# Layer 0 of all batches ahead of layer 1 as one sequence of 32 units

**Profiler page.** The page is one execution under the profiler, slowest core; times in us unless marked ns, Lnnn a source line. Parts: engine busy times, 40 slices in busy tenths (PEclk is TensorE's granted clock), DMA queues, the critical chain, the costliest instruction groups (busy, mean ns, idle before and its releaser), DMA issues.

```text
span 3326.7 us, 41727 instructions
## 1 busy us (share of the span) xinstructions
PE 2882.8 (87%) x12388; PEld 1712.0 (51%) x12388; DVE 2270.0 (68%) x3919; ACT 1215.4 (37%) x2228; POOL 359.4 (11%) x252
## 2 busy tenths in 40 slices
PE   4799997789799998778889999768979999977987
PEld 3677762222477775222257777322337777622224
DVE  3798857686378874668638885668835888566862
ACT  0233324256223332416513333333642333242561
POOL 3895000100000000020000000002000000001000
PEclk7899997689889998768989999777988999977898
DMA  7000003311000002223010000321201000033210
GB/s 235 13 3 6 0 3 87 64 36 21 24 13 6 3 1 62 44 48 55 1 33 7 6 0 1 73 56 31 49 1 33 7 6 0 3 87 64 35 21 26
DMA packets 89636, 105.26 MB, mean 32 GB/s; under 512 B 13862, under 2 KB 78187, under 8 KB 89136
## 3 DMA queue, kind: packets, MB, share of 16 engines
q1 hardware_dynamic: 88944, 102.52, 13.3%
q0 software_dynamic: 512, 0.53, 0.1%
HBM read 79.00 MB, written 23.47 MB: 31 GB/s over the span
## 4 chain that ended last, share of the span: by engine, by line
PE 59%; DVE 19%; issue 11%; SPq 4%; DMA 3%; ACT 2%; DVEq 0%; POOL 0%; ACTq 0%; POOLq 0%
DVE nmp L1133 8%; PE ps L816 4%; PE ps L582 3%; PE ps L583 3%; PE ps L611 3%; PE ps L568 3%; PE ps L614 3%; PE ps L615 3%; PE ps L599 3%; PE ps L613 3%; PE ps L612 3%; PE ps L602 3%; PE ps L601 3%; PE ps L603 3%; PE ps L600 3%
## 5 line engine op out<-in xcount | busy, mean ns | idle before, releaser
L896 ACT ACTIVATE pt<-ps 128x512 f32<-128x512 f32 x1088 | 564.7, 605 | 322.3 <-PE ps L754 321.6
L1133 DVE TENSOR_REDUCE nmp<-ps 128x1 f32<-128x401 f32 x1024 | 508.6, 566 | 106.8 <-PE ps L724 104.1
L724 PE MATMUL ps<-ks,qs 96*128 96x401 bf16 (+1 forms) x1280 | 458.3, 415 | 122.2 <-DMA qs<-scr_q 71.0
L840 ACT ACTIVATE pt<-ps 128x512 f32<-128x512 f32 x416 | 248.6, 598 | 854.8 <-PE ps L603 795.2
L754 PE MATMUL ps<-qs,ks 104*128 104x512 bf16 x1088 | 403.2, 418 | 31.2 <-DVE qs L1142 21.8
L1017 DVE TENSOR_TENSOR acc<-acc,pt 128x512 f32<-128x512 f32 x384 | 275.1, 716 | 211.1 <-ACT ph L841 201.9
L773 PE MATMUL ps<-pt,vg 128*32 128x512 f32 x2176 | 319.6, 654 | 42.8 <-DVE on L1150 38.2
L724 PEld LDWEIGHTS ps<-ks,qs 96*128 96x128 bf16 x1280 | 132.0, 105 | 368.2 <-DVE nmp L1133 134.8
L1019 DVE TENSOR_TENSOR pl<-pt,ph 128x512 fp32r<-128x512 f32 x416 | 301.2, 724 | 0.0
L754 PEld LDWEIGHTS ps<-qs,ks 104*128 104x128 bf16 x1088 | 104.1, 102 | 372.2 <-ACT pt L896 208.6
L990 DVE TENSOR_REDUCE nmp<-ps 128x1 f32<-128x402 f32 x512 | 271.2, 567 | 9.2 <-PE ps L583 4.5
(11 more groups left out here) (209 smaller groups left out, 4257.2 us busy)
## 6 DMA issues: line engine op xcount, KB each, us to landing
scr_kx<-stk SPq DMA_DIRECT2D x8, 1201.5 KB, 5.1
ks<-scr_kx SPq DMA_DIRECT2D x96, 100.1 KB, 3.4
ks<-scr_kx SPq DMA_DIRECT2D x96, 100.0 KB, 5.1
abuf<-scr_a SPq DMA_DIRECT2D x34, 256.0 KB, 2.6
ks<-scr_k SPq DMA_DIRECT2D x96, 64.0 KB, 3.1
qs<-scr_q SPq DMA_DIRECT2D x96, 64.0 KB, 2.9
qs<-scr_qx SPq DMA_DIRECT2D x96, 64.0 KB, 2.9
cn<-in_ctx SPq DMA_DIRECT2D x5, 1152.0 KB
```

The costliest lines, as they stand in the source:

```text
L724: pe.matmul(bank(4 + n % 4, kn), qs[p][0:MROW, i, span(P * q, P)], ks[p][0:MROW, i, span(k0, kn)], start=True, stop=True).then_inc(s["w1_f ...
L896: sc.activation(pt[:, n % 8, :], ps[:, score_bank(unit, n), :], ACT.Exp, scale=DH1 ** -0.5) \
L1133: dve.tensor_reduce(dst, ps[:, 4 + n % 4, 0:m], AX.X, ALU.max, negate=True) \
```

**Old kernel.**

| what | value |
|---|---|
| time, median of 3 | 3324.2 us (3319.49 to 3324.72) |
| profiled execution, its own time | 3328.48 us |
| span of its profile | 3326.7 us |
| TensorE matmul busy | 2882.8 us (87%) |
| VectorE busy | 2270.0 us (68%) |
| ScalarE busy | 1215.4 us (37%) |
| GpSimd busy | 359.4 us (11%) |
| granted TensorE clock, mean | 0.885 |
| chain that ended last | PE 59%, DVE 19%, issue 11%, SPq 4%, DMA 3%, ACT 2% |

**Reference program.**

```python
# B = 4, x (4, 512, 256), context (4, 1601, 192)
def layer0(x, context):                      # 8 heads of 256
    Q, K, V = heads(x @ Wq), heads(context @ Wk), heads(context @ Wv)
    attn = softmax(where(mask, Q @ K.T / sqrt(256), -inf))
    out = merge(attn @ V) @ Wo + x
    return layernorm(out) * gamma + beta
def linear(x, w, b): return x @ fake_quant_int8(w).T + b
def cross_attn(x, ctx, qw, kw, vw, ow, ob):  # 16 heads of 16
    attn = softmax(heads(linear(x, qw)) @ heads(linear(ctx, kw)).T * 16 ** -0.5)
    return linear(merge(attn @ heads(linear(ctx, vw))), ow, ob)
def layer1(x, context):
    n = ln1(x); x = cross_attn(n, n, ...1) + x
    x = cross_attn(ln2(x), context, ...2) + x
    hidden, gate = split(linear(ln3(x), ff1_w, ff1_b))     # 1024 each
    return linear(hidden * gelu(gate), ff2_w, ff2_b) + x
```

**Modification.** Layer 0 of all four batches is done first. The context's values and keys for layer 1 are projected there and go to DRAM with the layer-0 result. Layer 1 is then one unrolled sequence of 32 units: 16 self units, then 16 cross units. Every unit but the first has its maxima taken under the unit before, across batches too. Norms, projections, output projections and feed-forward ("side work") have fixed places among the tiles and share one PSUM bank; batches 0 and 1 are normalised and projected ahead of the first unit, and the feed-forward of batch 3 comes behind the last one. The sums of four units go through DRAM to be spread over partitions, one reciprocal is taken of all of them, and GpSimd multiplies. The core of the diff:

```diff
+NS = NB * NG
+NU = 2 * NS
+def is_cross(u):
+    return u >= NS
+def tiles_of(u):
+    return KT if is_cross(u) else QT
+def chunks_of(u):
+    return G * QT * (4 if is_cross(u) else 1)
+def batch_of(u):
+    return u % NS // NG
...
+def chunk_goal(u, k):
+    n = chunks_of(u + 1)
+    return min(n, -(-n * (k + 1) // (tiles_of(u) - 1)))
+SCORE_BANKS, VALUE_BANK, CHUNK_BANKS, SIDE_BANK = (0, 1, 2), 3, (4, 5, 6), 7
+SCORE_DEPTH, CHUNK_DEPTH = len(SCORE_BANKS), len(CHUNK_BANKS)
+KSLOTS, QSLOTS = 10, 3
...
+BEFORE, BEHIND = -100, 10 ** 6
+SELF_AT = {2: 0, 3: 12}
+CROSS_AT = {0: 25, 1: 42, 2: 60, 3: 74}
+FF_AT = {0: 124, 1: 176, 2: 228}
+NORM_PARTS = 4
+PLACE = {}
+for b in range(NB):
+    p = SELF_AT.get(b)
+    for name, d in (("a.t0", 10), ("a.t1", 11), ("a.q0", 12), ("a.q1", 14), ("a.k0", 16), ("a.k1", 18),
+                    ("a.v0", 20), ("a.v1", 21)):
+        PLACE[b, name] = BEFORE if p is None else p + d
+    p = CROSS_AT[b]
+    for name, d in (("b.o0", 0), ("b.o1", 2), ("b.t0", 9), ("b.t1", 10), ("b.x0", 11), ("b.x1", 13)):
+        PLACE[b, name] = p + d
+    p = FF_AT.get(b)
+    for name, d in ([("c.o0", 0), ("c.o1", 2), ("c.t0", 8), ("c.t1", 9)] + [(f"c.g{c}", 10 + c) for c in range(FC)] +
+                    [(f"c.h{c}", 19 + 2 * c) for c in range(FC)] + [("c.y0", 36), ("c.y1", 39)]):
...
+DEN_AT, REC_AT, MULT_AT = {}, {}, {}
+for a in range(2 * NB - 1):
+    p = GRP0[NG * (a + 1)]
+    DEN_AT[a], REC_AT[a], MULT_AT[a] = (p + 1, p + 3, p + 5) if a >= NB - 1 else (p + 1, p + 5, p + 8)
...
+                    sp.wait_ge(s["k_lo"], b * LOOP_TILES + 4 * i + 4)
+                    settle(sp)
+                    dst = stack_kx.rearrange("b (i g) h r d n -> (b i) (g h) r d n", i=2)[bass.ds(b * 2 + i, 1)] \
+                                  .rearrange("o h r d n -> (o h) r d n")
+                    for r0, rn, s0, sn in KRUNS:
+                        for r in range(rn):
+                            sp.dma_start(dst[:, r0 + r], stk[i][:, s0 + r % sn, :]).then_inc(s["kx_stored"], 16)
...
+            layer0_batch(0, True)
+            with sp.Fori(1, NB) as b:
+                layer0_batch(b, False)
+            sp.wait_ge(s["o0_done"], NB)
+            sp.wait_ge(s["ctx_hi"], 3 * (NB + 1))
+            sp.wait_ge(s["ctx_lo"], 2 * (NB + 1))
+            sp.wait_ge(s["ctx_mask"], NB + 1)
+            sp.wait_ge(s["keys_ready"], 3 * (NB + 1))
+            sp.wait_ge(s["kx_stored"], NB * KX_BATCH + 16)
...
+            sp.sem_inc(s["b_open"], 1)
+            for b in range(NB):
+                sp.dma_start(xres[b][:], residual[b]).then_inc(s[f"xr_back{b}"], 16)
...
+            def denominators(a):
+                sp.wait_ge(s["pv_free"], NG * (a + 1))
+                sp.dma_start(den_d[a], on[a % 2][DH1::2 * DH1, :, :].rearrange("h g n -> h (g n)")) \
+                  .then_inc(s["den_stored"], 16)
+                sp.wait_ge(s["den_stored"], 16 * (a + 1))
+                sp.dma_start(den[:], den_d[a].rearrange("h (p n) -> (h p) n", n=G * NG * NQ // P)) \
+                  .then_inc(s["den_loaded"], 16)
+            def reciprocals(a):
+                sp.wait_ge(s["rec1_done"], a + 1)
+                sp.dma_start(rden_d[a].rearrange("h (p n) -> (h p) n", n=G * NG * NQ // P), rdn[:]) \
+                  .then_inc(s["rden_stored"], 16)
+                sp.wait_ge(s["rden_stored"], 16 * (a + 1))
+                for h in range(G):
+                    sp.dma_start(rB[span(2 * DH1 * h, 2 * DH1), :, :].rearrange("p g n -> p (g n)"),
+                                 rden_d[a][h:h + 1, :].to_broadcast((2 * DH1, NG * NQ))).then_inc(s["rb_loaded"], 16)
...
+            def normalise(a):
+                pool.wait_ge(s["rb_loaded"], 16 * G * (a + 1))
+                pool.tensor_tensor(on[a % 2][:], on[a % 2][:], rB[:], ALU.mult).then_inc(s["on_ready"], 1)
...
+            def unit(u):
+                following = u + 1 < NU
+                sent, nk = 0, tiles_of(u)
+                for k in range(nk):
+                    goal = chunk_goal(u, k) if following else 0
                     for i in range(G):
...
+                        n = G * (GRP0[u] + k) + i
+                        if k == 0 and i % 2 == 0:
+                            pe.wait_ge(s["m1_rows"], 2 * u + 1 + i // 2)
+                        if n >= SCORE_DEPTH:
+                            pe.wait_ge(s["exp1_done"], n - SCORE_DEPTH + 1)
+                        pe.matmul(bank(SCORE_BANKS[n % SCORE_DEPTH]), ks[0:NSTK, key_slot(u, i), span(P * k, P)],
+                                  qs[0:NSTK, u % QSLOTS, i, :], start=True, stop=True).then_inc(s["qk1_done"], 1)
+                        upto = sent + -(-(goal - sent) // (G - i))
+                        for m in range(sent, upto):
+                            chunk(u + 1, m)
+                        sent = upto
+                    if following and k == nk - 1:
+                        max_rows1(u + 1)
+                    if k:
+                        values1(u, k - 1)
+                    now = first_place(u) + k
+                    for key in side_at(now):
+                        side(key)
+                    for b in range(NB):
+                        for half in range(2):
+                            if PLACE[b, f"c.y{half}"] + 1 == now:
+                                ff_output((b, f"c.y{half}"), 1)
+                values1(u, nk - 1)
+            pe.wait_ge(s["b_open"], 1)
+            for key in side_at(BEFORE):
+                side(key)
...
+            def values_out(u):
+                a = u // NG
+                if a >= 2:
+                    b, st = (a - 2) % NB, "bc"[(a - 2) // NB]
+                    for half in range(2):
+                        sc.wait_ge(s["side_full"], SIDE_INDEX[b, f"{st}.o{half}"] + 1)
+                sc.wait_ge(s["pv1_done"], GRP0[u + 1])
+                sc.activation(on[a % 2][:, u % NG, :], ps[:, VALUE_BANK, :], ACT.Copy).then_inc(s["pv_free"], 1)
...
+            def unit(u):
+                for k in range(tiles_of(u)):
+                    now = first_place(u) + k
+                    for i in range(G):
+                        n = G * now + i
+                        sc.wait_ge(s["qk1_done"], n + 1)
+                        if i == 0 and now >= 2:
+                            sc.wait_ge(s["pv1_done"], now - 1)
+                        sc.activation(pe1[:, n % 8, :], ps[:, SCORE_BANKS[n % SCORE_DEPTH], :], ACT.Exp, scale=DH1 ** -0.5) \
                           .then_inc(s["exp1_done"], 1)
...
+                    if k == 0 and u:
+                        values_out(u - 1)
+                    if k == tiles_of(u) - 1 and u + 1 < NU:
+                        max_rows1(u + 1)
+                    for key in side_at(now):
+                        side(key)
+                    for key in SPLITS:
+                        if PLACE[key] + 1 == now:
+                            middle(key)
+                    for b in range(NB):
+                        if PLACE[b, f"c.g{FC - 1}"] + 1 == now:
+                            gelu(b, 0)
+                            gelu(b, 1)
...
+                dve.wait_ge(s["kx_stored"], b * KX_BATCH + 16)
+                dve.wait_ge(s["ctx_hi"], b * 3 + 3)
+                dve.wait_ge(s["ctx_mask"], b + 1)
+                settle(dve)
...
+            def maxima1(u):
+                dve.wait_ge(s["c_free"], CH0[u + 1])
+                if u:
+                    dve.wait_ge(s["m1_full"], u)
+                if is_cross(u):
+                    then(dve.tensor_reduce(nm[:], nmp[:], AX.X, ALU.min))
+                m = nm[:].rearrange("p (i q) -> p q i", i=G).unsqueeze(3)
+                then(dve.tensor_copy(m2[:, :, :, 0:1], m))
+                dve.tensor_tensor(m2[:, :, :, 1:2], m, m2[:, :, :, 0:1], ALU.subtract).then_inc(s["m1_ready"], 1)
...
+            def unit(u):
+                sent = 0
+                for k in range(tiles_of(u)):
+                    if u + 1 < NU:
+                        goal = chunk_goal(u, k)
+                        for n in range(sent, goal):
+                            chunk_maximum1(u + 1, n)
+                        if sent < goal == chunks_of(u + 1):
+                            maxima1(u + 1)
+                        sent = goal
+                    side(first_place(u) + k)
+            dve.wait_ge(s["b_open"], 1)
+            for b in range(2):
+                for part in range(NORM_PARTS + 1):
+                    first_norm(b, part)
+                for part in range(NORM_PARTS):
+                    norm(b, "a", part)
+                rest((b, "a.q0"))
+                rest((b, "a.q1"))
+                low((b, "a.q0"))
+                rest((b, "a.k0"))
+                low((b, "a.q1"))
+                rest((b, "a.k1"))
+                low((b, "a.k0"))
+                low((b, "a.k1"))
+            for n in range(chunks_of(0)):
+                chunk_maximum1(0, n)
+            maxima1(0)
+            for u in range(NU):
+                unit(u)
```

(191 more changed lines are left out.)

997 lines of the change are left out of this document (533 added, 464 removed).

**Outcome.** Change in run time: -9.0%.

The changed kernel takes 3026.57 us (median of 4 runs, 3026.12 to 3030.11) against 3324.46 us: a ratio of 0.9105, 95% interval 0.9088 to 0.9123, faster by 298 us. Its profiled execution has a span of 3025.0 us and a mean granted clock of 0.946, where it was 0.885.

The account below looks back on a forecast made before the run. VectorE was taken to bound layer 1's units, with ScalarE's exponentials fitting underneath. 1,745 us ahead plus about 1,195 us of layer 1 gave near 2,940 us, raised to 2,980 us for in-order engines, between 2,880 and 3,110 us.

Parts of the forecast that it names:

- Work between attentions waits in turn and can be hidden: Between layer 1's attentions engines wait in turn (at 840 us TensorE busy 8.04 of 20 us); the change gives work to hide under.
- Inside an attention VectorE is the limit: Layer 1 units: VectorE busy 19.89 of 20 us; a maximum takes 0.50 us in cross units, 0.62 us in self units.
- The sum: Whole kernel: 1,745 us ahead of layer 1, then units 560 and 210, side work 170, stalls 90, opening 80, end 85 us.
- It removes 26.9 us of reciprocals for each batch: Layer 1: the change takes reciprocals off VectorE, 26.9 us of its work for each batch.
- The way to slower: Layer 1: side work holds up units as long as it stands alone, some 200 us per batch, about 3,400 us; slower 0.05.

**Why the prediction was right, and which terms were not.**

The forecast was 2,980 us between 2,880 and 3,110 us, faster; 3026.57 us were measured. Direction and range held; two terms were wrong by more than 100 us, and that they offset one another was luck.

**The main cause of the 298 us**: stretches between units, in which the engines waited in turn, were taken away. From the last self exponential to the first cross exponential the kernel before spent 70 us in each batch, 280 us in all; after the change the next exponential simply follows. The stretches between and around the units lost 562 us in all, and the units, which took over much of their work, grew by 256 us. The largest piece that was isolated is the maxima of each attention's first unit: putting them back in the open, with all else as changed, cost 110 us. The feed-forward, which looked like the natural thing to hide, gave nothing: with that of three batches put behind the last unit the kernel took 3008.8 us, 18 us less. The granted clock rose as well, from 0.885 to 0.946 in the mean: in the stretches that went it had been low (0.50 from 640 to 680 us), and in a cross unit it is 1.00. What the clock alone gave, no run took apart; layer 0's heads took the same time (1,420 and 1,423 us).

**"Work between attentions waits in turn and can be hidden": right, but at a price.** Of the 256 us that the units took back, 164 are the feed-forward of three batches: so much the units lost when it was put behind them. The first units' maxima had stood alone for 34.6 us ahead of a cross attention (first chunk at 642.0, first score at 676.5 us) and 13.1 us ahead of a self attention; of some 178 us for the four and three such sets that are now hidden, 110 were gained. Three sets under a cross unit gave 25 to 28 us each, the set under the last self unit 4 us: that unit has four tiles and took 47 us with the 64 maxima, about 30 more than other self units. Norms, transposes, projections and stores ahead of the cross units, the saving in the opening and the reciprocals (about 36 us in the kernel before) are what is left for the rest of the gain; no run of the changed kernel took these apart.

**"Inside an attention VectorE is the limit": the step that failed.** It came from a 20 us window of a cross unit, with 41 maxima and VectorE at 19.89 us, and it priced a cross unit at 64 maxima of 0.50 us plus 3 us, which is 35 us, and a self unit in the same way at 13 us. With no side work a cross unit measured 40.8 us, and self units with little of it 15 to 18 us. In the cross unit VectorE works 32.5 us and stands 3.4 us at the unit's end, which the 3 us cover. It also stands ten times for 0.48 us in between, and that the forecast had put at nothing.

Each of these halts comes with the block of value products, 1.00 us of TensorE in which no chunk (one block of scores for a maximum) arrives. A tile with five maxima takes 2.99 us, one with six 3.47 us. With exponentials and values in bfloat16 the block fell to 0.33 us by its starts, the halts were gone, a cross unit took 35.0 or 35.6 us, and the kernel took 2945.7 us. So the block is shown to be part of the cause. But the kernel before had the same block, and its window has no such halt: with six maxima a tile took 3.00 us. What differs in this hand-over is the number of PSUM banks for chunks, four before and three after, as the change gave one to side work. A fourth chunk in hand would keep VectorE busy for another 0.50 us, about as long as the halt; this is an estimate from the two traces, and no run gave the bank back. The sixteen self units hardly gained from bfloat16 (329 to 322 us), so why they took more than their price stays open. A count of whole units would have warned: in the kernel before, cross units with maxima under them took 40.6 to 47.0 us, with waits of their own.

That VectorE has no slack in this order either is shown by a reciprocal of 3.36 us in each unit, which cost 114 us for 107 us of work.

The Trainium skill, in "Perfetto Trace Analysis" under "Identifying the Most-Contended Engine", warns that matmul busy time is no good measure of how close TensorE is to its roofline, and judges its headroom by other measures. The trace agrees: from 2240 to 2260 us the profile counts 19.78 of 20 us busy for matmuls, yet a tile with six maxima takes 3.47 us there, and took 3.00 us before the change.

**The sum.** Layer 0 with its projections and stores was put at 1,745 us and ended at 1,638.5: set-up was 72 instead of 97 us, and a batch took 356 us of heads in the mean (380 the first, the others about 348) and 36 us of projections, output and waits, instead of 357 and 55. The units were put at 1,030 us and took 1,187. Of this, units without side work would be about 924 us (sixteen of 17.5, sixteen of 40.8, the last one shorter) instead of 770, 84 us of the difference in cross units and 70 us in self units; the other 263 us, where the sum had 170 + 90 for side work and stalls, hold 164 us of feed-forward and also the 64 maxima under the last self unit. The opening was 111 instead of 80 us, the end 88 instead of 85. So 107 us less ahead and 191 us more in layer 1: 84 us above the sum of 2,940 us, of which the forecast had added 40 for in-order engines.

**"It removes 26.9 us of reciprocals for each batch": removed, but worth less.** In the kernel before, a copy in the place of each reciprocal took 85 us off VectorE and 36 us off the time. Nearly all of it came in the last unit of each attention, whose value products had waited for the reciprocal of the unit before: those eight units became 34 us shorter, and the stretches behind them did not.

**The way to slower: half of it happened.** The forecast feared that side work would hold up the units for as long as it stands alone. For the feed-forward that is what came: 55 us per batch among the units, 49 us alone. But the 3,400 us would have needed the same of everything, and the 280 us from self to cross units went to nothing while the self units, with the first cross unit's maxima in the last of them, grew by 48 us (281 to 329).

**What to carry to other kernels.**

Work moved under a busy stretch is only hidden if the engine that executes it has free time *in the order of its instructions*: put the same work behind the loop once and compare, before arranging fifty places for it. A 20 us window at 41 operations shows what a stage can do, not what a unit costs; count whole units. It also holds only for the buffers that it was read with: here the price of a maximum came from four chunk banks and was used for three. And where two engines hand small buffers to one another, shorten the block in which one gives the other nothing (here the value products: 1.07 to 0.40 us for a tile was worth 81 us, at the lower precision of bfloat16).

The Trainium skill ("Perfetto Trace Analysis", "Optimization Strategy") says that interleaving regimes with different most-contended engines may improve performance. Both sides of that show here: maxima under another attention's exponentials gave 110 us, feed-forward under cross units cost 18.

**What the runs showed of the hardware.**

A reciprocal of 128x512 took 3.36 us on VectorE from PSUM and 3.34 us from SBUF, and a copy of the same shape from PSUM 0.69 us. Row maxima over 128x401 from PSUM took 0.50 us each in a row (49 in 24.58 us). Value products of 32 columns, four heads to a bank, took 1.07 us for a tile in float32 (eight records) and 0.40 us in bfloat16 (four): less than half.
